# Second attention of a decoder layer: value products one step later, keys and values one step earlier, rounding in pieces, and another split of the weights

## The chip, the cores and the metric

The kernel runs on one core of one Trainium2 chip. The metric is device time in microseconds (us) of one execution. Engines are called PE (TensorE: matmuls and transposes), DVE (VectorE), ACT (ScalarE), POOL (GpSimd) and SP (SyncE, which here only issues transfers). Each engine runs its own instructions in order and waits on semaphores.

## The reference, cut to what matters

Four sequences of 512 tokens of width 512 go through three sublayers, each followed by a layer norm:

```python
x = _layernorm(x + attn(x))            # 16 heads of 32, causal, quantised weights and tokens
x = _layernorm(x + xattn(x, context))  # the "second attention"
x = _layernorm(x + ffn(x))             # mixture of 64 experts

# xattn, per head group g of 8 (two query heads share a key and a value head of 128)
xq   = fp8(ln(x) / in_scale)           # in_scale: one per input channel, one set each for q, qx, k, v
q, k, v = ln(xq*in_scale @ wq), ln(xq*in_scale @ wk), xq*in_scale @ wv
core = softmax(q k^T * scale) v        # 512 x 512, for both heads
xout = softmax(qx kx^T * scale) vx     # against 64 context tokens
out  = fp8(cat(core, xout) / smooth) @ wproj
```

## The kernel before, in words

**First attention.** A loop over the four sequences `b`. DVE quantises the tokens (`act_quant`), PE projects them, four "quads" of heads follow with scores (`score_tiles`), maxima (`row_max`, `cut_max`), exponentials on ACT (`exps`), the larger of two exponentials on DVE (`best`, line 1256) and value products (`attend_quad`). POOL makes the low halves of the queries and keys, and then, twice in each sequence, `scale_weights(g)` (lines 417 to 435): it multiplies the second attention's weights of one head group by `in_scale` into float32 (line 422), rounds that to a high half in float16 (line 431), subtracts for the low half (line 433) and stores both halves to `wbd` in DRAM. The second attention reads them back group by group. At the end of a sequence DVE adds the projected attention to the tokens (line 1300), and SP stores the sum.

**Second attention.** The loop `group(it, front)` runs 32 times: `it` counts sequence times head group. Each engine has its own written-out order over the steps `i` = 0 to 9 (there are NS = 8 score tiles of 128 queries, four for each of the two heads). In step `i` PE turns the normalised probabilities of tile `i-2` (`turned`, line 932), makes the scores of tile `i+1` (`scores`), and, from step 5 on, the value products of tile `i-5` (`attend`, line 945). ACT copies the turned probabilities out of PSUM (`high(i-2)`), then takes the exponential of tile `i` (`exp`, line 611). DVE finds the row maximum of tile `i` and divides tile `i-1` by its sum (`normal`, lines 1403 and 1405).

Beside it, the projections of the next group `f = it+1` are made (`project`, line 873): queries of token tiles 2 and 3 in steps 4 and 5, their keys and values in steps 6 and 7. `tile_stats` on DVE takes their statistics (lines 1333 and 1338), POOL the inverse square root, `pair_scales` the factors, ACT (`normed`) and DVE (`last_normed`, line 1356) the normalised tiles. After the loop PE turns these tiles, `unit(f, 0)` to `unit(f, 4)` (line 897; ACT scales each at line 597 and frees its bank), and then `opening(f)` makes the next group's first scores (line 901) before the output products of this group (line 1028).

The context outputs are scaled by `output(2)` and `output(3)` in steps 3 and 4; those of the two heads, `output(0)` and `output(1)` (line 1398), in step 8 and after the loop. Both heads use bank 7 of PSUM, so `attend(4)` waits for `output(0)`. Then `fp8_bits` rounds all four parts, 128x2048, in five operations (lines 1191 to 1206).

What orders the copy `high` against the value products is one buffer `pt` of four blocks:

```python
def high(i):
    j = i % J
    act.wait_ge(s["tB_ps"], it * NS + i + 1)
    act.wait_ge(s["oT_ps"], it * NS + max(i - J + 1, 0))
    copy(pt[:, :, j * P:(j + 1) * P], ...)
```

In groups 2 to 5 of the first three sequences PE also turns a quarter of the next sequence's tokens (`turn_tokens`), and in groups 3 to 6 DVE quantises it between the other work.

Of the kernel before, what the change touches and what calls it, by code (L numbers as in the profile page):

```python
# [13 lines left out]
P = 128  # L14
B, S, D = 4, 512, 512
T = B * S
J = S // P
# [42 lines left out]
GK = GW * K  # L60

# [20 lines left out]
def build(nc, a):  # L82
# [21 lines left out]
    def carve(start, *tensors):  # L104
# [13 lines left out]
    (wqkv, wpa, raw_wb, scaled_wb, cut_wb, xin) = carve(  # L118
        0, ([K, 3 * D], BF16), ([K, D], BF16), ([2, K, GW], F16), ([K, GW], F32), ([2, K, GW], F16), ([2, J, D], F32))
# [3 lines left out]
    x_first = zln  # L123
# [170 lines left out]
    names = """raw_in0 raw_in1 scaled_ok high_w cut_ok cut_out0 cut_out1 x1_out x1_in0 x1_in1 x1_in2 wb_in0 wb_in1 wproj_in0 wproj_in1  # L294
# [34 lines left out]
    with nc.Block() as block:  # L329
        @block.sync  # L330
        def _(sp):
# [46 lines left out]
            for r in range(2):  # L378
                sp.wait_ge(s[f"cut_out{r}"], G // 2 * 16)
# [27 lines left out]
        def _(pool):  # L407
# [5 lines left out]
            def raw_weights(g):  # L413
                mine = a["wbT"].rearrange("p n c -> p (n c)").rearrange("p (k c) -> p k c", k=K)[:, :, g * GW:(g + 1) * GW]
                pool.dma_start(raw_wb[:, g % 2], mine).then_inc(s[f"raw_in{g % 2}"], 16)

            def scale_weights(g):

                pool.wait_ge(s[f"raw_in{g % 2}"], (g // 2 + 1) * 16)
                pool.wait_ge(s["cut_ok"], g)  # L420
                for q, c, w in ((2, 0, 2 * GD), (3, 2 * GD, 2 * GD), (0, 4 * GD, GD), (1, 5 * GD, GD)):
                    nc.gpsimd.tensor_tensor(scaled_wb[:, :, c:c + w], raw_wb[:, g % 2, :, c:c + w],
                                            scale_in[:, q, :].unsqueeze(2).to_broadcast([P, K, w]),
                                            ALU.mult).then_inc(s["scaled_ok"], 1)
                if g + 2 < G:
                    pool.wait_ge(s["scaled_ok"], (g + 1) * 4)
                    raw_weights(g + 2)
                pool.wait_ge(s["scaled_ok"], (g + 1) * 4)
                if g > 0:
                    pool.wait_ge(s[f"cut_out{(g - 1) % 2}"], ((g - 1) // 2 + 1) * 16)  # L430
                nc.gpsimd.tensor_copy(cut_wb[:, 0], scaled_wb).then_inc(s["high_w"], 1)
# [7 lines left out]
            for b in range(B):  # L439
# [11 lines left out]
                for g in range(2 * b, 2 * b + 2):  # L451
                    scale_weights(g)
# [20 lines left out]
            for r in range(2):  # L473
                pool.wait_ge(s[f"cut_out{r}"], G // 2 * 16)
# [1407 lines left out]
```

## Time and profile before

| | |
|---|---|
| median of 3 runs | 2823.37 us (2821.55 to 2826.03) |
| profiled execution, its own time | 2808.84 us |
| its span, first to last instruction | 2807.0 us |
| mean granted clock of PE | 0.864 of full speed |
| busy share of the span | PE 75%, DVE 61%, ACT 36%, POOL 18% |

The first attention lies at about 31 to 701 us of the span, the second at 701 to 2410 us, the experts after that. Busy matmuls are pipelined, so a busy PE is not PE at its peak. In rows of the profile the number in brackets is the time for which the engine sat idle ahead of the instruction, and what it waited for.

### The profile page before, as it was taken

How to read it: one execution, taken by the hardware profiler on the slowest of the kernel's cores; microseconds unless marked ns; L12 is line 12 of the kernel's file. 1: busy time of each engine (PE TensorE's matmuls, PEld its weight loads, DVE VectorE, ACT ScalarE, POOL GpSimd, SP SyncE). 2: the span in 40 equal slices, each digit the busy share in tenths (PEclk: the TensorE clock that was granted, in tenths of full speed). 3: DMA queues.
4: the chain of work that ended last, by engine and by line, in shares of the span. 5: the costliest groups of instructions: out<-in, count | busy, mean ns of one | idle time of the engine just before them, and what ended most of it. 6: DMA issues, size and time to landing. Idle time of an engine off the chain costs nothing. (4 is left out here: it accounts for less than half of the span.)

```text
span 2807.0 us, 40337 instructions
## 1 busy us (share of the span) xinstructions
PE 2118.0 (75%) x15066; PEld 1344.1 (48%) x15066; DVE 1716.5 (61%) x4507; ACT 1005.4 (36%) x2043; POOL 495.8 (18%) x437
## 2 busy tenths in 40 slices
PE   3766757666288888889898888898888988456672
PEld 1332323333266666666666666666666665322220
DVE  6556465554657777676777786776776666531124
ACT  1333424333144434434444444344344444111112
POOL 3305041140001101010010010010010000034453
PEclk9676766857689999999999999999999999678896
DMA  3212021010311111221111221111121110679997
GB/s 116 67 37 77 1 66 32 16 46 2 123 39 54 62 47 39 72 76 42 50 39 61 61 94 61 47 47 54 33 90 46 39 31 8 226 255 299 293 274 227
DMA packets 63031, 234.87 MB, mean 84 GB/s; under 512 B 10560, under 2 KB 15808, under 8 KB 51456
## 3 DMA queue, kind: packets, MB, share of 16 engines
q1 hardware_dynamic: 32144, 150.91, 14.5%
q0 software_dynamic: 17824, 54.08, 8.7%
q10 hardware_dynamic: 12880, 27.41, 3.0%
q8 instruction: 119, 1.95, 0.3%
q14 instruction: 64, 0.52, 0.1%
HBM read 212.04 MB, written 42.88 MB: 91 GB/s over the span
## 5 line engine op out<-in xcount | busy, mean ns | idle before, releaser
L497 ACT ACTIVATE region<-ps 128x512 f32<-128x512 f32 (+3 forms) x408 | 238.5, 599 | 562.3 <-PE ps L932 303.4
L873 PE MATMUL ps<-heavy 128*128 128x256 f16 (+1 forms) x4096 | 371.8, 247 | 44.6 <-issue 22.4
L873 PEld LDWEIGHTS ps<-heavy 128*128 128x128 f16 x4096 | 320.5, 98 | 127.0 <-issue 54.5
L411 POOL TENSOR_TENSOR region<-region,mhalf 128x10 f32<-128x10 f32 (+1 forms) x80 | 138.3, 1729 | 1353.0 <-DVE region L1320 1353.0
L901 PE MATMUL ps<-region 128*128 128x512 f32 (+1 forms) x1024 | 355.4, 480 | 27.5 <-ACT region L597 25.9
L611 ACT ACTIVATE region<-ps,region 128x512 f32<-128x512 f32 x256 | 178.4, 697 | 268.0 <-DVE region L1377 267.4
L945 PEld LDWEIGHTS ps<-region 128*128 128x128 f32 x2048 | 248.7, 192 | 38.6 <-issue 30.3
L945 PE MATMUL ps<-region 128*128 128x128 f32 x2048 | 263.0, 277 | 0.4 <-DVE region L1398 0.3
L1377 DVE TENSOR_REDUCE region<-ps 128x1 f32<-128x512 f32 x256 | 175.5, 686 | 89.6 <-PE ps L901 89.6
L692 PE MATMUL ps<-region 32*128 32x384 f16 (+3 forms) x1536 | 140.5, 390 | 105.7 <-DVE region L1236 75.5
L586 ACT ACTIVATE region<-ps,region 128x128 f32<-128x128 f32 x512 | 189.6, 471 | 83.1 <-DVE region L1348 83.1
L1256 DVE SCALAR_TENSOR_TENSOR region<-region 128x768 f32<-128x768 f32 (+1 forms) x96 | 144.1, 1502 | 94.6 <-ACT region L534 94.6
L932 PE MATMUL ps<-ident,region 128*128 128x128 f32 x1024 | 158.0, 277 | 57.2 <-DVE region L1405 54.2
L901 PEld LDWEIGHTS ps<-region 128*128 128x128 f32 x1024 | 167.5, 224 | 61.9 <-ACT region L597 36.6
L1236 DVE TENSOR_REDUCE region<-ps 128x2 f32<-128x1024 f32 (+3 forms) x128 | 101.6, 819 | 144.8 <-PE ps L740 144.8
L1028 PE MATMUL ps<-heavy,region 128*128 128x512 f16 x512 | 146.4, 441 | 24.6 <-DVE x L1472 11.7
L932 PEld LDWEIGHTS ps<-ident,region 128*128 128x128 f32 x1024 | 114.4, 141 | 100.9 <-DVE region L1405 88.1
L597 ACT ACTIVATE region<-ps,hln 128x512 f32<-128x512 f32 (+1 forms) x176 | 126.6, 746 | 71.6 <-PE ps L897 69.0
L530 ACT ACTIVATE region<-ps 128x768 f32<-128x768 f32 (+1 forms) x96 | 84.7, 882 | 188.3 <-PE ps L734 170.4
L1398 DVE TENSOR_SCALAR region<-ps,inv_smooth 128x512 bf16<-128x512 f32 x128 | 95.8, 748 | 91.3 <-PE ps L945 81.9
L897 PE MATMUL ps<-ident,region 128*128 128x128 f32 x640 | 98.1, 286 | 66.8 <-ACT region L597 41.3
L692 PEld LDWEIGHTS ps<-region 32*128 32x128 f16 x1536 | 60.0, 113 | 154.0 <-issue 107.8
(240 smaller groups left out, 3234.5 us busy)
## 6 DMA issues: line engine op xcount, KB each, us to landing
heavy<-wbd SPq DMA_DIRECT2D x32, 1536.0 KB, 6.3
heavy<-in_w1v1T SPq DMA_DIRECT2D x32, 1536.0 KB, 10.3
heavy<-in_wprojT POOLq DMA_DIRECT2D x32, 512.0 KB, 4.9
region<-in_w2a ACTq DMA_DIRECT2D x29, 512.0 KB, 5.3
wbd<-heavy POOLq DMA_DIRECT2D x8, 1536.0 KB, 5.4
region<-in_wkvxT SPq DMA_DIRECT2D x16, 512.0 KB, 3.9
region<-in_w2b ACTq DMA_DIRECT2D x29, 256.0 KB, 5.8
heavy<-in_wbT POOLq DMA_DIRECT2D x8, 768.0 KB, 6.8
```

The lines of the kernel that those rows point to most:

```text
L411: nc.gpsimd.tensor_tensor(out, in_, mhalf[0:out.shape[0], 0:n], ALU.pow).then_inc(done, 1)
L497: nc.scalar.activation(out, in_, ACT.Copy, scale=scale).then_inc(done, 1)
L586: ins = nc.scalar.activation(zu[:, j, u, :], src, ACT.Identity, scale=rB[:, j // 2, c:c + 1], bias=nB[:, j // 2, c:c + 1])
L611: nc.scalar.activation(pB[:, i % 2, :], bank[5 + i % 2][:], ACT.Exp, bias=mx[:, 1, i:i + 1], accum_out=mx[:, 2, i:i + 1]).then_inc(s["pB_o ...
L692: mm(out, halves[rows, g, part1, blk1], halves[rows, g, part2, blk2], start=first, stop=False, skip_group_check=True)
L873: last = mm(out, xq[:, f // G % 2, q, k, blk], wb[:, f % 2, part, k, c:c + w], start=(n == 0), stop=(n == 7))
L901: return mm(out, uf[:, q, blk], keys, start=True, stop=True)
L932: last = nc.tensor.transpose(bank[3 + i % 2][:, t * P:(t + 1) * P], pB[:, i % 2, t * P:(t + 1) * P], ident[:])
L945: last = mm(bank[7][:, blk], vB[:, it % 2, t, :], pt[:, t, blk], start=(t == 0), stop=(t == J - 1))
L1028: last = mm(bank[j % 2][:], cat[:, n, j * P:(j + 1) * P], wproj[:, it % 2, n * D:(n + 1) * D], start=(n == 0), stop=(n == NY - 1))
L1256: v.scalar_tensor_tensor(out=p, in0=p, scalar=EXP_RATIO, in1=e2[:, m % 2, :].rearrange("p (h s) -> p h s", h=2)[:, :, 0:w], op0=ALU.mult, ...
L1377: v.tensor_reduce(mx[:, 1, i:i + 1], bank[5 + i % 2][:], AX.X, ALU.max, negate=True).then_inc(s["max_ok"], 1)
```

## The change

Two parts.

*Second attention.* The value products stand six steps behind the scores instead of five: `attend(i-6)` from step 6, and `attend(4)` to `attend(7)` after the loop, with `unit(f, 0)` and `unit(f, 1)` between them. Keys and values of token tiles 2 and 3 are projected in steps 5 and 6 instead of 6 and 7. The turn of the next sequence's tokens moves from step 5 to step 0, its copy on ACT from step 6 to step 1. `output(0)` moves from step 8 to behind `last_normed`. The rounding is cut in three: the two context parts in steps 5 to 7, one head after `output(0)`, the other after `output(1)`; the sizes are 128x1024, 128x512 and 128x512.

*First attention.* POOL no longer splits weights. The pieces are now the four blocks `k` of input channels, one in each sequence, all head groups at once; with one channel on each partition the scale is a scalar per partition. ACT makes the high half behind its copy of the sums, DVE the low half in one operation per weight kind, `low_weights`: of `k = 0, 1, 2` after the quantisation of the following sequence, of `k = 3` ahead of the last sequence's line 1300. SP stores the halves, in two transfers for each `k`; all three engines that open the second attention wait for the last of these.

```diff
+WEIGHTS = ((2, 0, 2 * GD), (3, 2 * GD, 2 * GD), (0, 4 * GD, GD), (1, 5 * GD, GD))
 # SP, per sequence
                 sp.dma_start(x1d[b], x_first).then_inc(s["x1_out"], 16)
...
-            for r in range(2):
-                sp.wait_ge(s[f"cut_out{r}"], G // 2 * 16)
+                sp.wait_ge(s["lo_ok"], (b + 1) * 4)
+                for n in range(2):
+                    sp.dma_start(wbd[:, :, n, b, :].rearrange("g p c -> p g c"), cut_wb[:, n]).then_inc(s["cut_out"], 16)
+            sp.wait_ge(s["cut_out"], K * 2 * 16)
 # POOL
-                for g in range(2 * b, 2 * b + 2):
-                    scale_weights(g)
+                if b + 1 in (2, 3):
+                    pool.wait_ge(s["lo_ok"], b * 4)
+                    raw_weights(b + 1)
 # ACT, first attention
                 copy(sums, bank[7][:], s["sums_ok"])
+                act.wait_ge(s[f"raw_in{b % 2}"], (b // 2 + 1) * 16)
+                act.wait_ge(s["cut_out"], b * 2 * 16)
+                act.wait_ge(s["lo_ok"], b * 4)
+                for q, c, w in WEIGHTS:
+                    copy(cut_wb[:, 0, :, c:c + w], raw_wb[:, b % 2, :, c:c + w], s["hi_ok"], scale_in[:, q, b:b + 1])
 # DVE, first attention
+            def low_weights(k):
+                dve.wait_ge(s["hi_ok"], (k + 1) * 4)
+                for q, c, w in WEIGHTS:
+                    v.scalar_tensor_tensor(out=cut_wb[:, 1, :, c:c + w], in0=raw_wb[:, k % 2, :, c:c + w],
+                                           scalar=scale_in[:, q, k:k + 1], in1=cut_wb[:, 0, :, c:c + w], op0=ALU.mult,
+                                           op1=ALU.subtract).then_inc(s["lo_ok"], 1)
...
                 act_quant([xin[:, b % 2, j, :] for j in range(J)], 0, b, token_scales)
+                if b > 0:
+                    low_weights(b - 1)
...
+                if b == B - 1:
+                    low_weights(b)
                 dve.wait_ge(s["x1_out"], b * 16)
...
             dve.wait_ge(s["x1_out"], B * 16)
-            for r in range(2):
-                dve.wait_ge(s[f"cut_out{r}"], G // 2 * 16)
+            dve.wait_ge(s["cut_out"], K * 2 * 16)
 # ACT, second attention
-                    if i == 6 and b + 1 < B and 2 <= g <= 5:
-                        token_turned(b + 1, g - 2, 2)
                     if i >= 3:
                         high(i - 2)
                     if i < NS:
                         exp(i)
                     if i == 1:
                         high(0)
+                    if i == 1 and b + 1 < B and 2 <= g <= 5:
+                        token_turned(b + 1, g - 2, 2)
 # PE, second attention
-                    if i >= 5:
-                        attend(i - 5)
+                    if i >= 6:
+                        attend(i - 6)
...
-                                          (4, 2, "q"), (5, 3, "q"), (6, 2, "kv"), (7, 3, "kv")):
+                                          (4, 2, "q"), (5, 3, "q"), (5, 2, "kv"), (6, 3, "kv")):
...
+                    if i == 0 and b + 1 < B and 2 <= g <= 5:
+                        ...
+                        turn_tokens(b + 1, g - 2, 2)
...
-                    if i == 5 and b + 1 < B and 2 <= g <= 5:
-                        ...
-                        turn_tokens(b + 1, g - 2, 2)
+                attend(4)
                 attend(5)
+                if front:
+                    unit(f, 0)
                 attend(6)
                 if front:
-                    unit(f, 0)
+                    unit(f, 1)
                 attend(7)
                 if front:
-                    for n in range(1, NU + 1):
+                    for n in range(2, NU + 1):
                         unit(f, n)
                     opening(f)
...
-                pe.wait_ge(s["cat_ok"], it + 1)
+                pe.wait_ge(s["cat_ok"], (it + 1) * 3)
 # DVE, second attention
+                def rounded(first, last):
+                    dve.wait_ge(s["y_ok"], it * NY + (2 if first == 2 else 3 + first))
+                    dve.wait_ge(s["pr_ps"], it * J)
+                    cols = slice(first * S, last * S)
+                    return fp8_bits(yb[:, cols], eb[:, cols], cat.rearrange("p n c -> p (n c)")[:, cols], s["cat_ok"])
...
-                    if i == 8:
-                        output(0, s["oT_ps"], it * NS + J)
...
                         pair_scales(f, (3, 8).index(i))
+                    if i == 5:
+                        of_context = rounded(2, 4)
+                    if 5 <= i <= 7:
+                        next(of_context, None)
+                        next(of_context, None)
                     beside(i)
                 if front:
                     last_normed(f)
+                output(0, s["oT_ps"], it * NS + J)
+                list(rounded(0, 1))
                 output(1, s["oT_ps"], (it + 1) * NS)
...
-                list(fp8_bits(yb, eb, cat.rearrange("p n c -> p (n c)"), s["cat_ok"]))
+                list(rounded(1, 2))
```

## Rows read from the trace of the kernel before

**Rows 1.** The page's first line: span.

```profile
span 2807.0 us, 40337 instructions
```

**Rows 2.** Windows, second attention: length, busy by engine, PE clock, DMA share, GB/s.

```profile
740.00:2360.00 1620.00, 1400.12 (x9942) 1024.58 (x9942) 1143.66 (x3422) 696.15 (x1556) 165.40 (x120) 0.96 0.18 53
```

**Rows 3.** Timeline of PE, one group (`it` = 26): start, length, instruction [idle before].

```profile
2146.62 1.05 PE L945 MATMUL ps<-region 128*128 128x128 f32 x8
2147.51 1.06 PE L873 MATMUL ps<-heavy 128*128 128x128 f16 x16
...
2149.74 1.06 PE L873 MATMUL ps<-heavy 128*128 128x128 f16 x16
...
2153.58 0.66 PE L932 MATMUL ps<-ident,region 128*128 128x128 f32 x4 [1.45 <-DVE region L1405]
...
2159.09 1.04 PE L897 MATMUL ps<-ident,region 128*128 128x128 f32 x8
...
2163.61 2.86 PE L901 MATMUL ps<-region 128*128 128x512 f32 x18 [0.87 <-ACT region L597]
```

**Rows 4.** Timeline of DVE, the same group.

```profile
2147.43 0.15 DVE L1403 RECIPROCAL region<-region 128x1 f32<-128x1 f32 x1
...
2148.02 0.88 DVE L1333 BATCH_NORM_STATS2 region<-ps 128x6 f32<-128x128 f32 x4
2150.84 0.49 DVE L1338 BATCH_NORM_STATS2 region<-ps 128x6 f32<-128x128 f32 x2 [1.93 <-PE ps L873]
...
2153.44 0.75 DVE L1398 TENSOR_SCALAR region<-ps,inv_smooth 128x512 bf16<-128x512 f32 x1
...
2155.33 1.36 DVE L1356 TENSOR_SCALAR region<-ps,region 128x128 f32<-128x128 f32 x4
...
2160.08 0.69 DVE L1191 TENSOR_SCALAR region<-region 128x2048 bf16<-128x2048 bf16 x1
...
2162.26 1.22 DVE L1201 TENSOR_TENSOR region<-region 128x2048 bf16<-128x2048 bf16 x1
...
2166.50 0.69 DVE L1384 TENSOR_REDUCE region<-ps 128x8 f32<-128x512 f32 x1 [1.76 <-PE ps L901]
```

**Rows 5.** Timeline of ACT, the same group.

```profile
2145.96 0.60 ACT L497 ACTIVATE region<-ps 128x512 f32<-128x512 f32 x1 [2.33 <-PE ps L932]
2146.45 0.68 ACT L611 ACTIVATE region<-ps,region 128x512 f32<-128x512 f32 x1
...
2159.73 2.30 ACT L597 ACTIVATE region<-ps,hln 128x512 f32<-128x512 f32 x3 [0.55 <-PE ps L897]
```

**Rows 6.** Windows of 2 us around another group's opening (columns as rows 2).

```profile
1496.00:1498.00 2.00, 2.00 (x10) 1.61 (x8) 0.75 (x1) 0.00 (x0) 0.00 (x0) 0.65 0.00 0
...
1502.00:1504.00 2.00, 2.00 (x8) 0.79 (x6) 1.26 (x3) 0.92 (x3) 0.00 (x0) 0.64 0.00 0
```

**Rows 7.** Timeline of DVE, opening of that group.

```profile
1500.10 0.69 DVE L1384 TENSOR_REDUCE region<-ps 128x8 f32<-128x512 f32 x1 [3.34 <-PE ps L901]
```

**Rows 8.** Timeline of DVE, first attention and its end.

```profile
278.72 1.23 DVE L1256 SCALAR_TENSOR_TENSOR region<-region 128x1024 f32<-128x1024 f32 x1 [0.99 <-ACT region L534]
...
380.23 1.28 DVE L1224 SCALAR_TENSOR_TENSOR region<-ps,wmean,region 128x1024 f32<-128x1024 f32 x1 [3.26 <-PE ps L680]
...
412.80 6.02 DVE L1256 SCALAR_TENSOR_TENSOR region<-region 128x1024 f32<-128x1024 f32 x1 [0.89 <-ACT region L534]
...
706.01 2.47 DVE L1102 BATCH_NORM_STATS2 st<-x 128x6 f32<-128x512 f32 x4 [5.14 <-DMA x1d<-heavy]
```

**Rows 9.** Timelines of PE and POOL beside the slow row of rows 8.

```profile
419.83 1.15 PE L692 MATMUL ps<-region 32*128 32x384 f16 x18 [5.43 <-DVE region L1236]
...
411.99 5.73 POOL L422 TENSOR_TENSOR heavy<-heavy,scale_in 128x1024 f32<-128x1024 f16 x4
```

**Rows 10.** Transfers by line: count, size of one, median us to landing.

```profile
wbd<-heavy POOLq DMA_DIRECT2D x8, 1536.0 KB, 5.4
...
heavy<-in_wbT POOLq DMA_DIRECT2D x8, 768.0 KB, 6.8
```

More of the change, by code:

```diff
@@ L116, in carve @@
         return out
-    (wqkv, wpa, raw_wb, scaled_wb, cut_wb, xin) = carve(
-        0, ([K, 3 * D], BF16), ([K, D], BF16), ([2, K, GW], F16), ([K, GW], F32), ([2, K, GW], F16), ([2, J, D], F32))
+    (wqkv, wpa, raw_wb, cut_wb, xin, x_first) = carve(
+        0, ([K, 3 * D], BF16), ([K, D], BF16), ([2, G, GW], F16), ([2, G, GW], F16), ([2, J, D], F32), ([J, D], F32))
     (wb, wproj, xq, x_odd, zln, lnT, yq, eq) = carve(
@@ L411, in inv_sqrt, with raw_weights @@
                 nc.gpsimd.tensor_tensor(out, in_, mhalf[0:out.shape[0], 0:n], ALU.pow).then_inc(done, 1)
[L413 to L431, printed above, removed]
-                pool.wait_ge(s["high_w"], g + 1)
-                nc.gpsimd.tensor_tensor(cut_wb[:, 1], scaled_wb, cut_wb[:, 0], ALU.subtract).then_inc(s["cut_ok"], 1)
-                pool.wait_ge(s["cut_ok"], g + 1)
-                pool.dma_start(wbd[g], cut_wb).then_inc(s[f"cut_out{g % 2}"], 16)
+            def raw_weights(k):
+                mine = a["wbT"].rearrange("p n c -> p (n c)").rearrange("p (k g c) -> p k g c", k=K, g=G)[:, k]
+                pool.dma_start(raw_wb[:, k % 2], mine).then_inc(s[f"raw_in{k % 2}"], 16)
             raw_weights(0)
@@ L472, in _ @@
             pool.wait_ge(s["prA_ok"], B * J)
-            for r in range(2):
-                pool.wait_ge(s[f"cut_out{r}"], G // 2 * 16)
+            pool.wait_ge(s["cut_out"], K * 2 * 16)
             output_weights(0)
@@ L991, in group @@
                     for when, j, what in ((0, 0, "q"), (1, 1, "q"), (1, 0, "kv"), (1, 1, "kv"),
-                                          (4, 2, "q"), (5, 3, "q"), (6, 2, "kv"), (7, 3, "kv")):
+                                          (4, 2, "q"), (5, 3, "q"), (5, 2, "kv"), (6, 3, "kv")):
                         if front and i == when:
-                            if b + 1 < B and 2 <= g <= 5 and (j, what) == (2, "kv"):
+                            if b + 1 < B and 2 <= g <= 5 and (j, what) == (0, "kv"):
                                 pe.wait_ge(s["zT_ok"], (b + 1) * K + g - 1)
@@ L998, in group @@
                         turned(0)
+                    if i == 0 and b + 1 < B and 2 <= g <= 5:
+                        pe.wait_ge(s["z_u"], f * J)
+                        pe.wait_ge(s["v_ok"], f * NP)
+                        turn_tokens(b + 1, g - 2, 2)
                     if i == 2 and b > 0 and 2 <= g <= 5:
@@ L1304, in _ @@
             dve.wait_ge(s["x1_out"], B * 16)
-            for r in range(2):
-                dve.wait_ge(s[f"cut_out{r}"], G // 2 * 16)
+            dve.wait_ge(s["cut_out"], K * 2 * 16)
             def variances(slot, w, carry, then):
```

7 lines of the change are left out of this document (1 added, 6 removed).

## The prediction, made before the changed kernel ran

> **What bounds the kernel now.** I read the page first: the span is 2807.0 us [rows 1], and the profiled execution's own time 2808.84 us, 14.5 us under the median of the three runs. Differences are worked out in the span and added to the median, 2823.4 us. Then the windows by stage: over half of the time is the second attention, where PE is busy 1400 of 1620 us at a granted clock of 0.96 [rows 2]. No engine is full there, so the timelines of one group decide, read on PE, DVE and ACT side by side.
>
> In a group, steps 0 to 7 are a stream on PE with few gaps. What ends the group is a chain: the last key and value product (2149.74) [rows 3], its statistics, for which DVE waits 1.93 us (line 1338, 2150.84), POOL's power, `last_normed` (2155.33, 1.36 us long) [rows 4], ACT's copies, the five units with ACT between them [rows 5], the opening at 2163.61 [rows 3]. The rounding isn't in it: its fifth operation is over by 2164.8 (line 1201 starts at 2162.26, and another like it follows), and DVE then waits 1.76 us for the opening's products [rows 4].
>
> A second thing to see is the clock. In another group it fell after the three waits among the units and was at half, 1.2 GHz, between two windows that show 0.65 and 0.64 [rows 6]. There DVE waited 3.34 us for the opening [rows 7]. Of the 31 openings between groups, 13 show such a wait, 3.3 to 4.3 us against 1.76: about 2.0 us each [rows 4, 7].
>
> In the first attention, `best` takes 1.23 us; where POOL scales weights at the same time it took 6.02 us [rows 8, 9].
>
> **Second attention: the chain.** The two products that change places in steps 5 and 6 are equally long, 0.89 us (2147.51 less 2146.62) [rows 3]. So the turns and scores of steps 5 and 6 stay where they are; the last key and value product starts at 2147.51 instead of 2149.74, 2.23 us earlier. `attend(0)` takes the place of `attend(1)`, 2146.62, and ends at 2147.67.
>
> Here the change makes a wait. `high(4)` overwrites the block of `pt` that `attend(0)` reads. Today it started at 2145.96, released by the turn [rows 5]; it must now wait until 2147.7, 1.74 us later. Behind it in ACT's queue stands `exp(6)`: from 2146.45 [rows 5] to 2148.2, over at 2148.9. Behind that, on DVE, `normal(6)`: from 2147.43 to 2149.0. And behind `normal(6)` stand the statistics: 0.59 us later the queries' (0.88 us), so line 1338 at about 2150.5 instead of 2150.84 [rows 4]. Of 2.23 us, 0.35 are left. The two rounding operations of step 6 lie before this, in the wait for ACT; in the twelve groups that also quantise tokens, DVE has 1.22 us more in each of steps 5 and 6, and the wait of 1.93 us covers that as far as it still stands.
>
> Then `output(0)`: it now follows `last_normed`, which ends 5.85 us after line 1338 starts [rows 4], so at 2156.3; with its 0.75 us [rows 4], `attend(4)` starts at 2157.1. PE can do nothing else meanwhile, as the units stand behind it. Today these products were done while PE waited for the chain. From `attend(4)` to `unit(2)` PE has four products of 0.89 us and two turns of 0.52 us (half of 1.04) [rows 3]: 4.6 us, 2161.7. ACT takes a turned unit 0.64 us after its start, needs 0.77 us for each of units 2 and 3, and from there to the opening is 1.58 us as today [rows 3, 5]: 2165.5 against 2163.61, 1.9 us later. The chain would have to start 2.3 us earlier to break even. Over 31 groups: 59 us. The turn of tokens leaves the full step 5 for step 0 in twelve groups; between nothing and one turn, 0.52 us, each, I take 5 us off: **+54 us**. Moving the rounding forward saves nothing: it was covered by the units and the opening. Without them, in the last group alone, some 3 us are saved and about as much is lost to the later products.
>
> **Second attention: the clock.** PE will do `attend(2)` until about 2151.1, then wait for the last turn until about 2153.9 (today 1.45 us [rows 3], now some 2.7, as `normal(7)` stands behind the later statistics and the last rounding of 128x1024), work 1.4 us and wait 1.8 us for `output(0)`. That is 4.5 us of waiting in 6 us, more than any stretch of this group holds today, and ahead of the products that set the end. I take a fall of the clock in each group. Its price isn't shown for this place: nothing if it doesn't fall, 4.6 us if all products and turns up to `unit(2)` run at half clock; I take 2.0 us, as the nearest row, the opening, pays: **+62 us**. The fall among the units stays as frequent as it is.
>
> The Trainium skill (TensorE: Matmul & The Clock Gate, Part 1) says that the throttled clock is the default and that activity releases it; the trace agrees in that the low clock here follows waits on PE [rows 6]. By that rule value products between units might keep the clock up; this is the second rival.
>
> **First attention.** What goes: the collision of POOL with `best`. In each sequence the first of three slowed operations costs 4.8 us (6.02 less 1.23) [rows 8], and PE waits 5.43 us behind it [rows 9]; the others come when PE has other work. Four sequences: 19 us gained. Bounds: nothing, if PE's other waits take it over; 38 us, if two of the three count. The Trainium skill (SBUF — State Buffer, Who interferes with whom) says that a DVE instruction with two SBUF inputs contends with a POOL instruction that reads SBUF; the 6.02 us agree.
>
> What comes: ACT's four copies, 7 us by twelve copies of 0.60 us [rows 5], lie between its copy of the sums and the turns of the quantised output, where ACT waits for DVE's division and quantisation; if that cover were gone, 7 us in each sequence. `low_weights` is 6144 elements on each partition. By `best` (1.23 us for 1024) it takes about 7 us, by a 16-bit tensor operation (1.22 us for 2048) 3.7 us [rows 4, 8]; I take 7, the row of the same operation. DVE has 3.26 us free at that place [rows 8], so 3.8 us reach `scaled`. Behind this stand ACT's copies and the value projections, and PE has other products for about 1.5 us of it: 2.3 us in each of three sequences, 7 us (0 to 11). Ahead of the last line 1300 the gap is of the same size: 3 us (0 to 4).
>
> At the end DVE waited 5.14 us for the tokens' store [rows 8]. Now the last two stores of weights, 3 MB in rows of 1.5 KB, are issued behind it, and DVE, POOL and SP wait for them all. A store of 1.5 MB in long rows took 5.4 us, a load of 0.75 MB in rows of 1.5 KB 6.8 us [rows 10]. So between 5 us (both overlap with the tokens) and 20 us (four times 6.8 us, less overlap) more; I take 9. The sum of the first attention is 19 - 7 - 3 - 9: **0 us**, from -33 to +35.
>
> **Sum.** 54 + 62 + 0 = 116; 2823.4 + 116 is about **2940 us**.
>
> **Rivals.**
>
> *The chain is late, but the clock doesn't fall more often.* For it: today the stretch ahead of the last turn, with its 1.45 us of waiting, isn't where the clock falls. Against it: the waits double. Price: only +54 us, 2877 us.
>
> *The clock is held up.* Value products now stand between the first units, so PE has less idle time just ahead of the opening. If none of the 13 falls is left, 13 x 2.0 = 26 us come back, and with the late chain it is 2823 + 54 - 26 = 2851 us. Against it: the waits for units 3 and 4 stay, behind the last product, as ACT still does one unit after the other.
>
> *Faster: the keys and values win.* If ACT can take `high(4)` where it took it, because another copy was what it waited for, line 1338 starts the full 2.2 us earlier. The late `output(0)` is then paid for (0.1 us a group, 3 us in all), and a PE that waits less ahead of the units is one whose clock stays up: 26 us back, 5 us for the turns of tokens. 2823 + 3 - 31 = 2795 us. It decides from about 1.4 us on: 2.3 us to break even, less the 0.8 us a group that the clock gives back. For it: the products are indeed 2.23 us earlier, and groups differ in who is late. Against it: today `high(4)` is released by the turn [rows 5], so ACT stands idle ahead of it and has no slack that could hide a later `attend(0)`.
>
> *It does nothing that can be seen*: chain and first attention cancel, 2823 us.
>
> **Chances.** Late chain with more falls 0.45 (own range 2900 to 2985), late chain alone 0.2, late chain with the clock held up 0.07, faster 0.22, no change 0.06. About 0.2% is what a measurement can tell from no change. So slower by over 0.2% is 0.72, within 0.2% 0.06, faster 0.22. The range leaves out most of the faster case and little at the top: 2800 to 2985 us.
>
> **What would show each step.** Right: in the profile after, `high` (line 497's copy ahead of the sixth exponential) is released by line 945, not by a turn; the first product after the loop waits for line 1398 for over 1 us; the granted clock of the stage is under 0.96; `best` never takes over 1.3 us; DVE's wait ahead of line 1102 is over 10 us. Wrong: the statistics of line 1338 start 2 us earlier against the opening's time, or the clock of the stage rises towards 1.00. What would overturn the forecast is above all the clock: over half of the sum rests on falls at a place where none is seen today.

## The result, and the profile after

| | before | after |
|---|---|---|
| median | 2822.5 us (4 runs, 2815.2 to 2826.0) | 2913.0 us (4 runs, 2909.6 to 2916.3) |
| ratio, 95% interval | | 1.0324 (1.0298 to 1.0350) |
| profiled span | 2807.0 us | 2907.8 us |
| first opening starts (DVE) | 785.7 us | 781.6 us |
| from there to the opening of the last group (31 groups) | 1579.1 us | 1689.6 us |
| from there to the end | 442.2 us | 436.6 us |

The changed kernel is 3.2% slower, which is 90.5 us by the medians and 100.8 us by the two spans: -4.1 ahead of the first opening, +110.5 in the 31 groups, -5.6 behind them. The last stretch varies in every kernel measured here, from 431 to 448 us, so nothing is read from it.

The page's first line, and the windows of the stretch of [rows 2], now after (columns as there). In the same 1620 us PE does fewer products, and its clock is 0.91 where it was 0.96:

```profile
span 2907.8 us, 40683 instructions
```

```profile
740.00:2360.00 1620.00, 1360.34 (x9313) 1010.47 (x9314) 1116.99 (x3514) 651.58 (x1460) 167.10 (x114) 0.91 0.17 53
```

The timelines of the same group (`it` = 26), for [rows 3 to 5]. `attend(0)` starts at 2226.22, which is 2146.62 before: 79.6 us lie between the two frames. PE after:

```profile
2226.22 1.05 PE L932 MATMUL ps<-region 128*128 128x128 f32 x8
2227.11 1.06 PE L860 MATMUL ps<-heavy 128*128 128x128 f16 x16
...
2233.41 0.65 PE L919 MATMUL ps<-ident,region 128*128 128x128 f32 x4 [2.44 <-DVE region L1404]
2233.90 1.35 PE L932 MATMUL ps<-region 128*128 128x128 f32 x8
2236.99 3.78 PE L932 MATMUL ps<-region 128*128 128x128 f32 x16 [1.75 <-DVE region L1397]
2240.57 0.99 PE L884 MATMUL ps<-ident,region 128*128 128x128 f32 x4
...
2247.27 4.53 PE L888 MATMUL ps<-region 128*128 128x512 f32 x18 [0.87 <-ACT region L584]
```

ACT after: the first two rows are `high(4)` and `exp(6)`.

```profile
2227.38 0.60 ACT L479 ACTIVATE region<-ps 128x512 f32<-128x512 f32 x1 [4.14 <-PE ps L932]
2227.87 0.68 ACT L598 ACTIVATE region<-ps,region 128x512 f32<-128x512 f32 x1
```

DVE after: `normal(6)`, the statistics of tile 3 (lines 1332 and 1337, before 1333 and 1338), `last_normed`, `output(0)`, and the next group's opening.

```profile
2228.68 0.17 DVE L1402 RECIPROCAL region<-region 128x1 f32<-128x1 f32 x1 [1.56 <-ACT region L598]
...
2229.28 0.89 DVE L1332 BATCH_NORM_STATS2 region<-ps 128x6 f32<-128x128 f32 x4
2230.07 0.48 DVE L1337 BATCH_NORM_STATS2 region<-ps 128x6 f32<-128x128 f32 x2
...
2234.92 1.36 DVE L1355 TENSOR_SCALAR region<-ps,region 128x128 f32<-128x128 f32 x4
2236.19 0.75 DVE L1397 TENSOR_SCALAR region<-ps,inv_smooth 128x512 bf16<-128x512 f32 x1
...
2251.84 0.69 DVE L1383 TENSOR_REDUCE region<-ps 128x8 f32<-128x512 f32 x1 [5.37 <-PE ps L888]
```

Read them together. The last key and value product starts right behind `attend(0)`, 2.2 us earlier than before, as the change means it to. But `high(4)` is now released by a value product, where a turn released it [rows 5] (both stand at line 932, each in its own kernel), and `exp(6)`, `normal(6)` and the statistics follow it one behind the other: line 1337 starts at 2150.5 in the frame of before, where it started at 2150.84. Then `output(0)` waits its turn behind `last_normed`, and `attend(4)` stands 1.75 us for it.

The granted clock in windows of 2 us of that group (the third figure from the right):

```profile
2232.00:2234.00 2.00, 0.59 (x5) 0.59 (x6) 1.32 (x4) 0.00 (x0) 1.74 (x1) 1.00 0.75 311
2234.00:2236.00 2.00, 1.25 (x9) 0.95 (x7) 1.34 (x6) 0.66 (x2) 0.59 (x1) 0.63 0.00 0
...
2238.00:2240.00 2.00, 2.00 (x11) 2.00 (x11) 0.81 (x2) 0.04 (x1) 0.00 (x0) 0.50 0.00 0
...
2242.00:2244.00 2.00, 2.00 (x20) 2.00 (x20) 0.19 (x1) 1.15 (x2) 0.00 (x0) 1.00 0.00 0
...
2248.00:2250.00 2.00, 2.00 (x10) 1.71 (x9) 0.00 (x0) 0.00 (x0) 0.00 (x0) 0.54 0.03 8
```

The clock falls twice: behind PE's waits ahead of the last turn and of `attend(4)`, so that `attend(4)` and `attend(5)` take 3.78 us (2.05 at full clock, below), and again among the units. Taken over such windows (2 x 2 us x what the clock lacks to 1.00), the 31 groups spend 113.5 us at half clock before, in 13 falls, and 275.4 us after, in 41: 18 of them 15 to 19 us ahead of an opening, thus around `attend(4)`, 19 among the units (12 of the 31 openings wait 3.70 us, the other 19 wait 5.3 to 5.8), four elsewhere. In a group where the clock held, the stop of `attend(4)` and the way to the opening look like this:

```profile
2027.30 2.05 PE L932 MATMUL ps<-region 128*128 128x128 f32 x16 [2.03 <-DVE region L1397]
...
2035.51 2.86 PE L888 MATMUL ps<-region 128*128 128x512 f32 x18 [0.76 <-ACT region L584]
```

The first attention and its end, for [rows 8]: `low_weights(0)` and `low_weights(3)`, and the first statistics of the second attention, behind the stores.

```profile
203.50 7.00 DVE L1201 SCALAR_TENSOR_TENSOR heavy<-heavy,scale_in 128x2048 f16<-128x2048 f16 x4
...
677.58 7.00 DVE L1201 SCALAR_TENSOR_TENSOR heavy<-heavy,scale_in 128x2048 f16<-128x2048 f16 x4
...
702.19 2.47 DVE L1092 BATCH_NORM_STATS2 st<-x 128x6 f32<-128x512 f32 x4 [12.74 <-DMA wbd<-heavy]
```

`best` never takes over 1.23 us, where it took up to 6.02 [rows 8], and PE's wait behind it is 1.14 us instead of 5.43 [rows 9]. The marks at which POOL begins a sequence (38.2, 200.7, 364.5, 528.3) lie 162.5, 163.8 and 163.8 us apart; before (38.5, 206.9, 374.1, 541.3) it was 168.4, 167.2 and 167.2.

### The profile page after: what moved, and what is told of

Same layout as the page of the kernel before. It is cut to its first block and busy times, and to the rows that moved or that the text cites. A ratio compares the mean times of both kernels' runs of the same rounds, so it can differ in the third digit from the quotient of the medians.

```text
span 2907.8 us, 40683 instructions
## 1 busy us (share of the span) xinstructions
PE 2178.1 (75%) x15058; PEld 1398.9 (48%) x15066; DVE 1737.4 (60%) x4843; ACT 1026.0 (35%) x2059; POOL 378.9 (13%) x377
## 5 line engine op out<-in xcount | busy, mean ns | idle before, releaser
L932 PE MATMUL ps<-region 128*128 128x128 f32 x2048 | 310.2, 305 | 61.3 <-DVE region L1397 61.3
L413 POOL TENSOR_TENSOR region<-region,mhalf 128x10 f32<-128x10 f32 (+1 forms) x80 | 149.7, 1871 | 1439.4 <-DVE region L1319 1439.4
L932 PEld LDWEIGHTS ps<-region 128*128 128x128 f32 x2048 | 288.3, 218 | 84.4 <-DVE region L1397 69.1
L888 PEld LDWEIGHTS ps<-region 128*128 128x128 f32 x1024 | 173.8, 233 | 59.9 <-ACT region L584 37.3
L1254 DVE SCALAR_TENSOR_TENSOR region<-region 128x768 f32<-128x768 f32 (+1 forms) x96 | 100.4, 1046 | 98.1 <-ACT region L516 98.1
L1404 DVE TENSOR_SCALAR region<-region 128x512 f32<-128x512 f32 x256 | 124.6, 487 | 9.1
```

The source lines that it names most:

```text
L413: nc.gpsimd.tensor_tensor(out, in_, mhalf[0:out.shape[0], 0:n], ALU.pow).then_inc(done, 1)
L888: return mm(out, uf[:, q, blk], keys, start=True, stop=True)
L932: last = mm(bank[7][:, blk], vB[:, it % 2, t, :], pt[:, t, blk], start=(t == 0), stop=(t == J - 1))
```

## The experiments

Each kernel was run beside the kernel before. All twelve in one table: the ratio to before in the same set, and from one profiled execution of each the start of the first opening, the 31 groups, and what they spent at half clock.

| run | median, us | ratio (95%) | first opening | 31 groups | at half clock |
|---|---|---|---|---|---|
| before | 2811 to 2815 in four sets (2822.5 in the set of the result) | 1 | 785.7 | 1579.1 | 113.5 |
| after | 2913.0 | 1.0324 (1.0298 to 1.0350) | 781.6 | 1689.6 | 275.4 |
| split alone | 2811.2 | 0.9998 (0.9985 to 1.0010) | 780.7 | 1583.9 | 125.2 |
| five steps | 2781.5 | 0.9903 (0.9880 to 0.9925) | 779.0 | 1563.3 | 70.5 |
| six blocks | 2850.1 | 1.0133 (1.0111 to 1.0155) | 779.4 | 1625.0 | 155.8 |
| output early | 2802.9 | 0.9964 (0.9947 to 0.9982) | 781.9 | 1590.5 | 109.1 |
| two fixes | 2784.4 | 0.9901 (0.9878 to 0.9924) | 783.4 | 1555.7 | 91.4 |
| clock held | 2866.1 | 1.0188 (1.0151 to 1.0226) | 783.9 | 1640.9 | 108.3 |
| kv late | 2820.5 | 1.0027 (1.0006 to 1.0047) | 782.6 | 1590.2 | 122.4 |
| pool back | 2928.6 | 1.0403 (1.0373 to 1.0432) | 796.5 | 1690.3 | 279.5 |
| together | 2778.0 | 0.9890 (0.9850 to 0.9930) | 779.3 | 1555.7 | 94.4 |
| together filled | 2748.1 | 0.9769 (0.9738 to 0.9799) | 783.6 | 1525.0 | 9.1 |
| best | 2733.7 | 0.9720 (0.9699 to 0.9741) | 770.0 | 1525.4 | 9.4 |
| before filled | 2767.2 | 0.9835 (0.9819 to 0.9851) | 784.4 | 1542.8 | 7.8 |

**Split alone**: the hunks of the diff that belong to the first attention, on the kernel before.

> The kernel before with the new weight split of the first attention alone; the second attention is untouched. The two kernels differ by 4.1 us in the start of the first opening (785.7 before, 781.6 after). Theory (the two parts are separate): first opening at 781.6, the 31 groups behind it take 1579 us as before, the whole 2818 us (2812 to 2822). Rival (the split also disturbs the second attention, whose weights are now stored in short rows and whose heavy buffer is laid out anew): the 31 groups take more than 1590 us, the whole 2835 us or more.

Measured: no difference that can be told (0.9998; 2811.2 us lies just under the range, as the kernel before itself took 2813.5 us in this set). The first opening came 5.0 us earlier and the 31 groups took 4.8 us more, with 11.7 us more at half clock. The rival fell, and the whole loss is the second attention's.

**Five steps**: after, with the value products back in their old steps.

```diff
-                    if i >= 6:
-                        attend(i - 6)
+                    if i >= 5:
+                        attend(i - 5)
...
-                attend(4)
                 attend(5)
...
+                    if i == 8:
+                        output(0, s["oT_ps"], it * NS + J)
...
-                output(0, s["oT_ps"], it * NS + J)
                 list(rounded(0, 1))
```

> The kernel after with the value products back at five steps behind the scores, and the rounding input of the first output back in step 8; keys and values one step earlier, token turns in step 0, rounding in pieces and the new split all stay. Theory (the copy high(4), which waits for the value product attend(0), starts the lengthening; 1.9 us of chain and 2.2 us of clock in each of 31 groups): high(4) comes out 1.5 to 2 us earlier, both prices go, 2913 - 31 x 4.1 = 2786 us (2765 to 2815), which would be faster than before. Rival (keys and values one step earlier, or the rounding in pieces, cost the time; the wait of high(4) only shifts idle time): 2880 us or more.

Measured: 2781.5 us, as the theory had it, and faster than before. `high(4)` is released by the turn again (ACT, the same group):

```profile
2128.16 0.60 ACT L479 ACTIVATE region<-ps 128x512 f32<-128x512 f32 x1 [3.23 <-PE ps L919]
```

So the later value products are the part that costs, and the rest of the change together gains. Which of the two waits that they bring weighs how much is asked by the next three.

**Six blocks**: the first wait taken away alone.

```diff
+    def turned_block(i):
+        n = i % 6
+        return pt[:, :, n * P:(n + 1) * P] if n < J else pt_more[:, n - J]
...
-                    act.wait_ge(s["oT_ps"], it * NS + max(i - J + 1, 0))
-                    copy(pt[:, :, j * P:(j + 1) * P],
+                    act.wait_ge(s["oT_ps"], it * NS + max(i - 6 + 1, 0))
+                    copy(turned_block(i),
```

> The kernel after with the order of all engines unchanged, but the turned probabilities have six blocks in place of four, so that high(4) and high(5) wait for no value product. Theory: exp(6), normal(6) and line 1337 come 1.6 to 1.9 us earlier in each group, and all behind them as well, 31 x 1.9 = 59 us: 2854 us; the stop of attend(4) behind the output line stays, and with it most of the lower clock (if the clock held up as well, 2795). Rival (the wait of high(4) is hidden and the place of the output line behind last_normed alone costs the time): the same as after, 2905 to 2915 us.

Measured: the 31 groups are 64.6 us shorter, 2.1 us each. The stop of `attend(4)` stays, as expected, yet it is not always followed by a fall (27 falls instead of 41). PE in a group where it wasn't:

```profile
2288.53 2.05 PE L937 MATMUL ps<-heavy,region 128*128 128x128 f32 x16 [2.03 <-DVE region L1403]
```

**Output early**: the second wait taken away alone.

```diff
+                    if i == NS + 1:
+                        attend(i - 6)
                     if i >= 3:
                         turned(i - 2)
...
-                    if i >= 6:
+                    if 6 <= i <= NS:
                         attend(i - 6)
...
                         normal(i - 1)
+                    if i == NS:
+                        output(0, s["oT_ps"], it * NS + J)
...
-                output(0, s["oT_ps"], it * NS + J)
                 list(rounded(0, 1))
```

> The kernel after with two moves at the end of the group: attend(3) ahead of turned(7), and the output line of bank 7 right behind normal(7), ahead of pair_scales, where VectorE idled 1.27 us for GpSimd's power. high(4) still waits for attend(0). Theory (attend(4) stood behind output(0), which stood behind last_normed; TensorE waited 1.75 us there and then ran the value products at half clock): unit 0 starts when last_normed ends, some 4 us earlier; 31 x 2.1 = 65 us if the stop only moves ahead of unit 0 and the clock falls there in the same way (2848 us), 31 x 4.2 = 130 us if it doesn't (2783). Rival (high(4)'s wait alone sets the end of the group): 2900 to 2915 us.

Measured: 99.1 us less in the 31 groups, 3.2 each, between the two cases of the theory. `attend(4)` runs at once behind the last turn and at full clock, and unit 0 waits for ACT's copies, as it did before the change (0.51 us there). The profiled execution was the longest of ten (2821.1 us, the median is 2802.9), so the 99.1 us are rather too few:

```profile
2152.54 0.66 PE L919 MATMUL ps<-ident,region 128*128 128x128 f32 x4 [1.55 <-DVE region L1406]
2153.20 2.05 PE L932 MATMUL ps<-region 128*128 128x128 f32 x16
2156.42 0.66 PE L884 MATMUL ps<-ident,region 128*128 128x128 f32 x4 [1.17 <-ACT region L573]
```

**Two fixes**: six blocks and output early in one kernel.

> The kernel after, value products still six steps behind the scores, with both of its new waits taken away: six blocks for the turned probabilities (alone 64.6 us less in the 31 groups) and attend(3) and the output line moved forward (alone 99.1 us less). Theory (two waits one behind the other on the same chain, each with its own price): the gains add up but for what the clock gives back only once; the 31 groups take 1530 to 1565 us, the whole 2745 to 2780 us, so that six steps are no worse than five. Rival (the late value products have a price of their own, as four of them stay for the end of the group): the 31 groups stay at 1585 us or more, the whole at 2800 us or more.

Measured: 1555.7 us, 133.9 less than after, where the single gains sum to 163.7: they overlap by 30, or by more, as the gain of output early was read from a long execution. The total is a little above the band, as the stretches ahead of and behind the groups came out long; the rival fell. The statistics of tile 3 start 30.55 us behind their group's opening (2127.35 less 2096.80), where it was 32.56 before (2150.84 less 2118.28). Before, then in this kernel:

```profile
2118.28 0.69 DVE L1384 TENSOR_REDUCE region<-ps 128x8 f32<-128x512 f32 x1 [1.75 <-PE ps L901]
```

```profile
2096.80 0.69 DVE L1391 TENSOR_REDUCE region<-ps 128x8 f32<-128x512 f32 x1 [3.70 <-PE ps L893]
...
2127.35 0.48 DVE L1345 BATCH_NORM_STATS2 region<-ps 128x6 f32<-128x128 f32 x2
```

That is 2.0 us earlier, nearly all of the 2.2 us by which the key and value product was moved. With both waits gone, the change as it stands makes the kernel 1% faster.

**Clock held**: after, with products that nobody reads where PE waits.

```diff
+                    if i == NS:
+                        filler(2)
+                    if i == NS + 1:
+                        filler(1)
```

> The kernel after with three further products in each group into bank 5, whose result nobody reads: two behind attend(2), one behind attend(3), where TensorE waited 2.44 and 1.75 us. They take away nothing that others wait for; each is a score product of 0.9 us at full clock. Theory (of the 4.1 us that a group lost, 1.9 is the late chain and some 2.2 is the clock that fell in these two waits, attend(4) and attend(5) running 3.78 us in place of 2.05): the rows of the line of attend show 2.1 us for attend(4) and attend(5), and the whole is 31 x 2.2 = 68 us shorter, 2845 us (2825 to 2870). Rival 1 (the lower clock costs nothing on the path, since unit 0 waits for VectorE in any case): 2905 to 2915 us. Rival 2 (the added products themselves stand in the way): above 2920 us.

Measured: 48.7 us less in the 31 groups, not 68. PE in the same group: two added products ahead of the turn, one ahead of `attend(4)`, which with `attend(5)` takes 2.05 us.

```profile
2195.80 1.88 PE L888 MATMUL ps<-region 128*128 128x512 f32 x4
2198.41 0.66 PE L919 MATMUL ps<-ident,region 128*128 128x128 f32 x4 [0.73 <-DVE region L1413]
2198.90 1.06 PE L932 MATMUL ps<-region 128*128 128x128 f32 x8
2199.80 1.02 PE L888 MATMUL ps<-region 128*128 128x512 f32 x2
2201.99 2.05 PE L932 MATMUL ps<-region 128*128 128x128 f32 x16 [1.17 <-DVE region L1406]
```

At half clock this kernel spends what the kernel before spends (108.3 and 113.5 us), so it parts the loss of 110.5 us: 61.8 us that it still has over before is the chain (and whatever the added products cost, which it can't show), 48.7 us is the clock. The parting is good to a few us: the falls are not the same ones, 17 here, 15 of them among the units, against 13 before, all among the units.

**Kv late**: five steps, with the keys and values back in steps 6 and 7.

```diff
-                                          (4, 2, "q"), (5, 3, "q"), (5, 2, "kv"), (6, 3, "kv")):
+                                          (4, 2, "q"), (5, 3, "q"), (6, 2, "kv"), (7, 3, "kv")):
```

> The kernel of the run five steps (2781 us, 29 to 32 us under before) with the key and value projections of tiles 2 and 3 back in steps 6 and 7; rounding in pieces, the token turns in step 0 and the new split stay. Theory (the early projections fill TensorE where it waited ahead of turned(7), so the chain gains 0.3 us a group and the clock falls among the units less often, 8 openings with a fall in 32 against 14): 31 x 0.35 = 11 us and some 6 falls of 2.5 us, 15 us, go back: 2807 us (2795 to 2815). Rival (the rounding in pieces, which frees VectorE ahead of the opening, or the token turns make the gain): 2778 to 2788 us.

Measured: the 31 groups lengthen by 26.9 us, as expected in sum, with 52 us more at half clock; the whole by 39, some 5 us over the range. The statistics wait for the product again, and the last turn waits 2.05 us, longer than the 1.45 before the change: a rounding operation of 0.69 us now stands ahead of `normal(7)`.

```profile
2098.35 0.49 DVE L1336 BATCH_NORM_STATS2 region<-ps 128x6 f32<-128x128 f32 x2 [1.93 <-PE ps L860]
```

```profile
2101.70 0.66 PE L919 MATMUL ps<-ident,region 128*128 128x128 f32 x4 [2.05 <-DVE region L1403]
2102.36 3.68 PE L932 MATMUL ps<-region 128*128 128x128 f32 x16
```

So the gain of five steps comes from the early keys and values, and the rival fell: what is left of the change without them is rather a loss (1590.2 us against 1579.1). No run parts the rounding in pieces from the turns of tokens in step 0.

**Pool back**: after, with GpSimd's work of the old split put back, for nobody.

```diff
+                for g in range(2 * b, 2 * b + 2):
+                    for n, (q, c, w) in enumerate(WEIGHTS):
...
+                        nc.gpsimd.tensor_tensor(
...
+                    nc.gpsimd.tensor_copy(half, wqkv[:, :, 0:GW]).then_inc(dose_ok, 1)
...
+                    nc.gpsimd.tensor_tensor(half, wqkv[:, :, 0:GW], wqkv[:, :, GW:2 * GW], ALU.subtract).then_inc(dose_ok, 1)
```

> The kernel after, with work put back on GpSimd in the first attention: per sequence two rounds of four multiplications, a copy and a subtraction of the sizes that the old split had, on the 16-bit weights of the first attention and into an unused part of the same buffer. Nobody waits for them but GpSimd's next loads, and their results are not used. Theory (VectorE's line best ran 6.02 us in place of 1.23 when it met GpSimd's work in the same memory, and this meeting was what the new split took away, some 25 us in four sequences): rows of best of 4 us and more come back, the first attention grows by 20 to 28 us, the whole to 2937 us (2930 to 2945). Rival (the gain came from the loads and stores of GpSimd's queue, or from the waits that the old split made): best stays at 1.23 us, 2908 to 2918 us.

Measured: the first opening comes 14.9 us later, where 20 to 28 were expected, and the whole is 15.7 us longer (2928.6, just under the range). `best` doubles rather than taking four times as long and more, and a small cut of 16 elements takes 4.64 us in place of 0.17, in the first sequence:

```profile
80.45 2.44 DVE L1269 SCALAR_TENSOR_TENSOR region<-region 128x1024 f32<-128x1024 f32 x1 [0.89 <-ACT region L531]
...
90.64 4.64 DVE L1258 TENSOR_SCALAR region<-region 128x16 f16<-128x16 f32 x1
```

The cut is over at 95.28, right behind a subtraction of GpSimd that ends at 95.25:

```profile
88.67 6.58 POOL L446 TENSOR_TENSOR heavy<-heavy 128x3072 f16<-128x3072 bf16 x1
```

From POOL's mark to the next, the first sequence takes 167.7 us (38.34 to 206.04); it took 168.4 before and 162.5 after, so of 5.9 us gained, 5.2 are given back. That DVE runs slower beside GpSimd is shown; that all of the gain came from there isn't, since the added work read other data.

**Together**: five steps and six blocks, and step 6 in the order turn, scores, both projections, `attend(1)`.

> The kernel of the run five steps, with six blocks for the turned probabilities, and turned(4) and scores(7) ahead of the last key and value projections: step 6 runs turned(4), scores(7), both projections, then attend(1). Theory (the next late thing is scores(7), for which VectorE idled 1.39 us ahead of its row maximum, and the last projection, for which the statistics of line 1336 wait): the statistics, GpSimd's power, last_normed and unit 0 all start 0.85 us earlier, 31 x 0.85 = 26 us: 2755 us (2740 to 2768). Rival (the end of the group is set elsewhere, or TensorE's idle time then falls in one longer wait and the clock falls more often): 2775 to 2800 us.

Measured: the undisturbed groups fall from 47.9 to 46.8 us, as expected, but the 31 groups give only 7.6 us, as time at half clock rose from 70.5 to 94.4 us. In the total it can't be told from five steps: a miss, by the rival's second half.

**Together filled**, and **before filled**: again products that nobody reads, here the identity times values. Together filled has them ahead of `attend(5)` (512 columns), unit 4 (512) and the opening (384); before filled ahead of unit 3 (256), unit 4 (512) and the opening (384). The first is shown.

```diff
+                    mm(bank[5][:, 0:n], ident[:], vB[:, it % 2].rearrange("p t c -> p (t c)")[:, 0:n], start=True, stop=True)
...
-                attend(4)
+                filler(S)
                 attend(5)
...
+                        if n == UK:
+                            filler(S)
                         unit(f, n)
+                    filler(3 * P)
                     opening(f)
```

> The kernel of the run together (2778 us; 94 us of its 31 groups at half clock, in 14 falls, ten of them within 6 us ahead of an opening) with three idle-time products in each group into bank 5: ahead of attend(5), ahead of unit 4 and ahead of the opening, where TensorE waits 0.97, 1.10 and 0.87 us. Nobody reads them. Theory (the falls among the units follow these waits, and each costs 2.0 to 2.5 us, by the wait ahead of the opening of 5.4 to 6.2 us against 3.70): ten falls go, 20 to 25 us: 2755 us (2740 to 2768). Rival (the added products delay the units by as much as the clock gives back): 2772 to 2795 us.

> The kernel before, with nothing of the change, and three idle-time products in each group into bank 5: of 256 columns ahead of unit 3, of 512 ahead of unit 4, of 384 ahead of the opening, where TensorE waited 0.43, 0.87 and 0.87 us. Nobody reads them. Theory (the clock's price among the units is a thing of its own, which the kernel before paid as well, in 13 of 31 groups): the 31 groups take 26 to 33 us less than 1579.1, the whole 2786 us (2775 to 2795), with next to no time at half clock. Rival (what the added products gave in the run together filled was a gain of that order of work alone; here they stand in the way): 2805 to 2825 us.

Measured: 30.7 us less in the 31 groups of together, 36.3 in those of before, both some 3 to 6 us more than expected; the whole of before filled, 2767.2 us, lies 8 us under its range. Next to no half clock is left (9.1 and 7.8 us), and every opening waits the short time, 3.70 and 1.75 us. PE in together filled, where line 943 is the added product; below it, the whole stretch in windows, first this kernel, then before:

```profile
2111.70 1.02 PE L943 MATMUL ps<-region,ident 128*128 128x512 f32 x2
2112.97 0.66 PE L889 MATMUL ps<-ident,region 128*128 128x128 f32 x4 [0.24 <-ACT region L590]
2113.46 0.81 PE L943 MATMUL ps<-region,ident 128*128 128x384 f32 x2
2114.49 2.86 PE L893 MATMUL ps<-region 128*128 128x512 f32 x18 [0.22 <-ACT region L590]
```

```profile
800.00:2300.00 1500.00, 1375.99 (x9840) 991.72 (x9839) 1152.51 (x3629) 679.17 (x1520) 171.81 (x116) 1.00 0.19 55
```

```profile
800.00:2300.00 1500.00, 1310.94 (x9323) 956.76 (x9321) 1081.18 (x3220) 655.26 (x1466) 155.91 (x113) 0.97 0.18 55
```

The waits are filled now, and the path did not move for it: from unit 4 to the opening it is 1.52 us (2114.49 less 2112.97), as in together (2132.66 less 2131.14).

**Best**: together filled, with the waits between the two attentions moved (GpSimd's in the same way, not shown).

```diff
-            dve.wait_ge(s["x1_out"], B * 16)
-            dve.wait_ge(s["cut_out"], K * 2 * 16)
...
+                if n == 1:
+                    dve.wait_ge(s["x1_out"], B * 16)
                 token_normed(0, n)
+            dve.wait_ge(s["cut_out"], K * 2 * 16)
```

> The kernel of the run together filled, and the waits between the two attentions moved to where the memory is used: VectorE waits for the last store of weights ahead of the quantised tokens and for the store of tokens ahead of the second normalisation, not ahead of the first statistics; GpSimd waits for the last low half, not for its store. Theory (after, VectorE waited 12.74 us there for stores, and what follows is a chain of VectorE, GpSimd, TensorE and ScalarE up to the first opening): the statistics start at once, the first opening comes 8 to 13 us earlier than in the run together (779.3), and the whole is as much shorter than together filled. Rival (the weights of the first group, which must be stored and read back, arrive too late): the first opening stays within 3 us, as TensorE then waits for the weights.

Measured: 2733.7 us, 2.8% under before and 6.2% under after. The first statistics start at once behind the last sum, and of 12.74 us of waiting 3.87 are left, ahead of the quantised tokens:

```profile
688.41 2.47 DVE L1107 BATCH_NORM_STATS2 st<-x 128x6 f32<-128x512 f32 x4
...
704.68 1.67 DVE L1152 TENSOR_SCALAR heavy<-heavy,inv_in 128x512 bf16<-128x512 f32 x4 [3.87 <-DMA wbd<-heavy]
```

The first opening came 9.3 us earlier than in together and 13.6 us earlier than in together filled.

## Why the prediction was right, and where its sizes were off

The forecast was 2940 us, slower than before; measured are 2913. The chain came as it was worked out; that the clock falls behind PE's new waits was right too, but not how often and where. Chain and clock were forecast as 116 us in the 31 groups and cost 110.5: that this is so near is in part luck, as one came out too small and the other too large. By the steps:

- **The chain, +54: 62 measured.** `high(4)` released by the value product, the statistics at 2150.5, `attend(4)` behind `output(0)`: each came where the sum had it, to 0.3 us, up to `output(0)` at 2156.6, and so did PE's two waits (2.44 and 1.75 us, forecast as 2.7 and 1.8). The 1.9 us a group hold (61.8 us over 31 groups is 2.0). What was taken off for the turns of tokens, 5 us, can't be seen. The rival "keys and values win" had the right condition: with `high(4)` free and `output(0)` moved (two fixes), the statistics do start 2.0 us earlier and the kernel is faster than before.
- **The clock, +62: 49 measured. This is the term that was mis-sized most.** "A fall of the clock in each group" was wrong twice. From the start of `attend(4)` to the opening it is 8.21 us in eleven groups, where the clock held, and 9.85 to 10.93 in the other twenty: 41 us in all, 2.0 us each. So the price was right and the count was not. And "the fall among the units stays as frequent as it is" missed six more there, 19 instead of 13; they added little, as DVE's longer waits for the opening are 34 us in sum now and were 29 before (2.2 each, which the prediction read as 2.0). Counted so, the clock took 46 us more (41 + 34 - 29), near the 49 of clock held. The rival "the clock is held up" fell: value products between the first units held nothing.
- **The first attention, 0: -4 measured, from terms that were each off.** That they cancel is luck. The collision gave more: 5.9 us from mark to mark in the first sequence, where nothing was added to DVE, so by estimate some 24 us in four, not 19. ACT's four copies (5.96 us there) lie in its wait, as forecast: 5.67 us are left of 11.52. `low_weights` took 7.00 us, as the row of the same operation gave; in the next two sequences the gain is 3.4 us, so it costs some 2.5 us each (2.3 taken). Ahead of the last sum it cost 4.6 us, over the bound of 4 (the sequence led by 16.0 us ahead of it and by 11.4 behind the last sum): PE waits 3.33 us for DVE ahead of the last two projections, which write to the two banks that DVE has to read first. The wait for the stores grew by 7.6 us (12.74 less 5.14), 9 taken.
- **The rounding moved forward saves nothing: so it was.** DVE's idle time ahead of an undisturbed opening grew from 1.76 to 3.70 us instead.
- **The base.** The difference of the spans, 100.8 us, was forecast as 116; that is 15 us of the miss of 27. Another 10 us of the miss is no step of it: the profiled execution before lay 14 us under its median, that of after 3 us.

What a microsecond at half clock costs can be read three times: 36.3 us for 105.7 (before filled), 30.7 for 85.3 (together filled), 48.7 for 167.1 (clock held), thus 0.29 to 0.36. The Trainium skill (TensorE: Matmul & The Clock Gate, HAM oscillation — how this bites in real kernels) reckons half of the throttled time as the penalty; by that rule the 162 us that the change added would have cost, by estimate, 81 us. The measurement decides: 49 us. That PE is often not what the path waits for would explain it, but no run shows how much of that time this is.

The Trainium skill (SBUF — State Buffer, Who interferes with whom) names one shared port pair of VectorE and GpSimd as the only contention between engines. The rows of pool back agree in that a cut of 0.17 us takes 4.64 and ends 0.03 us behind GpSimd's subtraction; that there is no other contention no run here shows.

## What to carry to other kernels

Before moving a reader of a buffer later, look for the writer that waits for it, and for what stands behind that writer on its in-order engine: here a copy in a ring of four blocks gave back 1.9 of 2.2 us gained elsewhere. Where TensorE waits in short stretches ahead of its critical work, a product that nobody reads, no longer than the wait, was worth 1.6% on the unchanged kernel. And wait where a buffer is used, not where a stage begins.

## What the runs showed of the hardware

- How much TensorE waits in a group does not tell how often its clock falls: in together the wait of 0.93 us ahead of the last turn was gone and the undisturbed group 1.1 us shorter, and the time at half clock rose from 70.5 to 94.4 us. The mean clock of all executions says the same: 0.872 to 0.874 in the four of five steps, 0.845 to 0.869 in the four of together.
- A tiny DVE operation can suffer most beside GpSimd: a cut of 16 elements took 4.64 us in place of 0.17, while `best` on 1024 elements went from 1.23 to 2.44 us.
- A store of 1.5 MB in rows of 1.5 KB took 9.0 us to land (median of eight), one in long rows 5.4 us [rows 10]. The two also differ in queue (SP's and POOL's) and in what runs beside them, so that the rows alone make the difference isn't shown:

```profile
wbd<-heavy SPq DMA_DIRECT2D x8, 1536.0 KB, 9.0
```
